# A softmax on ScalarE, zeros by transfer, high parts first, and the last two heads tile by tile in a four-layer transformer kernel

### Which function is being tuned?

```python
def _L2_xattn_ref(q, latent_kv, Wq, Wkv_expand, Wout):
    ...
    qh = qp.reshape(b, sq, NH, HD).transpose(0, 2, 1, 3)      # 16 heads of 32
    ...
    scores = jnp.einsum('bqhd,bkhd->bhqk', qh, kh) * inv_sqrt_d
    causal = jnp.tril(jnp.ones((sq, sk), dtype=bool))
    scores = jnp.where(causal, scores, jnp.finfo(scores.dtype).min)
    attn = jax.nn.softmax(scores, axis=-1)
    out = jnp.einsum('bhqk,bhkd->bqhd', attn, vh)
    out = out.transpose(0, 2, 1, 3).reshape(b, sq, H)
    return out @ Wout.T
...
x = x + _L0_xattn_ref(_layernorm(x, axis=-1), ctx_512, ...)
x = x + _L0_attn_ref(_layernorm(x, axis=-1), ...)
x = x + _L0_ffn_ref(_layernorm(x, axis=-1), ...)
...
```

### What does the change do?

The diff has four parts. In x0, x1 and x3 the output weights get four buffers instead of two, and the last two heads are multiplied tile by tile. Products of tokens take high by high, then the weights' low part, then the tokens' low part, and wait for the latter only there; the latent of a0 and a3 moves to another bank. In x2 VectorE takes the negated maximum alone; ScalarE's exponential reads the bank tile by tile with the maximum as bias and sums in its accumulator, the scale having gone into the queries. The memsets become two transfers from a small tile of zeros, issued early in a1. f2 and f3 are as before.

```diff
-        w2_hi, w2_lo = [[carve_r(512) for _ in range(2)] for _ in range(2)]
+        w2_hi, w2_lo = [[carve_r(512) for _ in range(4)] for _ in range(2)]
...
-            def three(out, parts, k=None, start=True, stop=True):
+            def three(out, parts, start=True, stop=True, first=None):
                 for n, (w, a) in enumerate(parts):
+                    if first and n == 2 * KT:
+                        pe.wait_ge(sem("xn_lo"), KT * (before(first, "xsplit") + 1))
                     m = pe.matmul(out, w, a, start=start and n == 0, stop=stop and n == len(parts) - 1)
                 return m
...
+                def last_outs():
+                    pe.wait_ge(sem("w2_lo"), h0 + H)
+                    for t in range(TT):
+                        for h in (H - 2, H - 1):
+                            for n, (a, w) in enumerate(out_parts):
+                                m = out_part(t, h, a, w, stop=h == H - 1 and n == 2)
+                            if t == TT - 1:
+                                m.then_inc(sem("xout_done"), 1)
+                            elif h == H - 1:
                                 m.then_inc(sem("acc_ready"), 1)
-                    m.then_inc(sem("xout_done"), 1)
...
                     return three(bank[b], [(w[:, k * P:(k + 1) * P], a[:, k, :]) for w, a in
-                                           ((hi, xa_hi), (hi, xf_lo), (lo, xa_hi)) for k in range(KT)])
+                                           ((hi, xa_hi), (lo, xa_hi), (hi, xf_lo)) for k in range(KT)], first=first)
...
-                        from_tokens(3, *chunk(0)).then_inc(sem("latent_ready"), 1)
+                        from_tokens(5, *chunk(0), first=st).then_inc(sem("latent_ready"), 1)
...
                     if h >= 2:
-                        pe.wait_ge(sem("shifted"), h0 + h - 1)
+                        pe.wait_ge(sem("exp_done"), h0 + h - 1)
...
                 def query(g, b):
                     act.wait_ge(sem("q_ready"), q0 + g + 1)
-                    copy(gqn[g], bank[b], "q_got")
+                    act.activation(gqn[g], bank[b], ACT.Identity, scale=ATTN["x2"]["scale"]).then_inc(sem("q_got"), 1)
...
                 def soft(h):
                     act.wait_ge(sem("shifted"), h0 + h + 1)
-                    act.activation(gpr[h % 2], gpr[h % 2], ACT.Exp, scale=ATTN["x2"]["scale"]).then_inc(sem("exp_done"), 1)
+                    if h >= 2:
+                        act.wait_ge(sem("pT_ready"), h0 + h - 1)
+                    for t in range(TT):
+                        m = act.activation(gpr[h % 2][:, t, :], bank[h % 2][:, t * P:(t + 1) * P], ACT.Exp,
+                                           bias=(smax, smax2)[h % 2][:, t:t + 1], accum_out=(ssum, ssum2)[h % 2][:, t:t + 1])
+                    m.then_inc(sem("exp_done"), 1)
...
+                def largest_of(h):
+                    dve.wait_ge(sem("s_ready"), h0 + h + 1)
+                    dve.tensor_reduce((smax, smax2)[h % 2], bank[h % 2].rearrange("p (t k) -> p t k", t=TT), AX.X, ALU.max,
+                                      negate=True).then_inc(sem("shifted"), 1)
+                def divided(h):
+                    dve.wait_ge(sem("exp_done"), h0 + h + 1)
+                    inverse = (sinv, sinv2)[h % 2]
+                    then(dve.reciprocal(inverse, (ssum, ssum2)[h % 2]))
+                    dve.tensor_tensor(gpr[h % 2], gpr[h % 2], spread(inverse.unsqueeze(2), [P, TT, P]), ALU.mult
+                                      ).then_inc(sem("normed"), 1)
                 for h in range(H + 2):
                     if h < H:
-                        if h >= 2:
-                            dve.wait_ge(sem("pT_ready"), h0 + h - 1)
-                        shift(h0, h, h % 2, gpr[h % 2])
+                        largest_of(h)
...
                     if 1 <= h <= H:
-                        normalise(h0, h - 1, gpr[(h - 1) % 2])
+                        divided(h - 1)
...
+            def clear():
+                z = zerob[:, :].bitcast(F32)
+                for i, t in enumerate((kv, kvT)):
+                    pool.dma_start(t[:, :].rearrange("p (n c) -> p n c", c=256),
+                                   z[:, None, :].broadcast_to([P, B * NK * DC // 256, 256])
+                                   ).then_inc(sem(f"cleared{i}"), 16)
...
                     raw_part(0)
+                    if st == "a1":
+                        clear()
...
-            def clear():
-                for t in (kv, kvT):
-                    pool.memset(t[:, :], 0.0).then_inc(sem("cleared"), 1)
```

More of the change, by code:

```diff
@@ L349, in program @@
         assert at[0] <= turned_at
-        soft = sb("soft", [P, 4 * TT])
-        smax, smax2, ssum, sinv = [soft[:, i * TT:(i + 1) * TT] for i in range(4)]
+        soft = sb("soft", [P, 6 * TT])
+        smax, smax2, ssum, ssum2, sinv, sinv2 = [soft[:, i * TT:(i + 1) * TT] for i in range(6)]
         at[0] = turned_at
@@ L855, in head @@
                     if h == 0:
-                        pe.wait_ge(sem("xn_lo"), KT * (before(st, "xsplit") + 1))
+                        pe.wait_ge(sem("xn_hi"), KT * (before(st, "xsplit") + 1))
                     else:
@@ L859, in head @@
                     three(bank[4][:, :], [(w[:, k * P:(k + 1) * P], a[:, k, :]) for w, a in
-                                          ((wq1_hi, xr_hi), (wq1_hi, xf_lo), (wq1_lo, xr_hi)) for k in range(KT)]
-                          ).then_inc(sem("first_ready"), 1)
+                                          ((wq1_hi, xr_hi), (wq1_lo, xr_hi), (wq1_hi, xf_lo)) for k in range(KT)],
+                          first=st if h == 0 else None).then_inc(sem("first_ready"), 1)
                 def big(h):
@@ L980, in out_weights, with out_part @@
                               ).then_inc(sem("w2_ready"), 1)
+                def out_part(t, h, a, w, start=False, stop=False):
+                    return pe.matmul(acc[t][:, :], a[:, t, h // 2, :, :, h % 2].rearrange("p b s -> p (b s)"), w[h % 4],
+                                     start=start, stop=stop)
+                out_parts = ((qc_hi, w2_hi), (qc_lo, w2_hi), (qc_hi, w2_lo))
                 def out(h):
                     pe.wait_ge(sem("w2_lo"), h0 + h + 1)
-                    for n, (a, w) in enumerate(((qc_hi, w2_hi), (qc_lo, w2_hi), (qc_hi, w2_lo))):
-                        closing = h == H - 1 and n == 2
+                    for n, (a, w) in enumerate(out_parts):
                         for t in range(TT):
-                            m = pe.matmul(acc[t][:, :], a[:, t, h // 2, :, :, h % 2].rearrange("p b s -> p (b s)"), w[h % 2], start=h == n == 0,
-                                          stop=closing)
-                            if closing and t < TT - 1:
+                            m = out_part(t, h, a, w, start=h == n == 0)
+                    m.then_inc(sem("xout_done"), 1)
[3 more added lines that the diff above has]
+                        for h in (H - 2, H - 1):
+                            for n, (a, w) in enumerate(out_parts):
+                                m = out_part(t, h, a, w, stop=h == H - 1 and n == 2)
+                            if t == TT - 1:
+                                m.then_inc(sem("xout_done"), 1)
+                            elif h == H - 1:
                                 m.then_inc(sem("acc_ready"), 1)
-                    m.then_inc(sem("xout_done"), 1)
                 if xi:
@@ L1014, in latent_xattn @@
                 pe.wait_ge(sem("ctx_lo"), g0 + GROUPS)
[L1015 to L1021, removed]
-                    out(h)
+                out_weights(2)
+                for h in range(H - 2):
+                    if h + 3 < H:
+                        out_weights(h + 3)
+                    out(h)
+                if st == "x3":
+                    pe.wait_ge(sem("w2_lo"), h0 + H - 1)
+                    pe.wait_ge(sem("wstat_done"), stats_before("f3"))
+                    pe.matmul(bank[2][:, 0:8], ones, wpart[:, 0:8], start=True, stop=True
+                              ).then_inc(sem("wtotal_ready"), 1)
+                last_outs()
             def roped(st):
@@ L1029, in roped, with from_tokens @@
                 mask = maskb[:, int(ATTN[st]["mask"] == "causal"), None, :].broadcast_to([P, TT, P])
-                def from_tokens(b, hi, lo):
+                def from_tokens(b, hi, lo, first=None):
                     return three(bank[b], [(w[:, k * P:(k + 1) * P], a[:, k, :]) for w, a in
-                                           ((hi, xa_hi), (hi, xf_lo), (lo, xa_hi)) for k in range(KT)])
+                                           ((hi, xa_hi), (lo, xa_hi), (hi, xf_lo)) for k in range(KT)], first=first)
                 def from_latent(b, hi, lo, c=(c_hi, c_lo)):
@@ L1149, in out @@
                     m.then_inc(sem("out_done"), 1)
-                pe.wait_ge(sem("xn_lo"), KT * (before(st, "xsplit") + 1))
+                if st == "a1":
+                    pe.wait_ge(sem("xn_lo"), KT * (before(st, "xsplit") + 1))
+                else:
```

(49 more changed lines are left out.)

### Where does the old version spend its time?

How to read it: one execution, slowest core, us unless ns; L and a number is a source line. 1 busy time by engine, 2 the same in 40 slices (tenths; PEclk the granted TensorE clock), 3 DMA queues, 4 the chain that set the end, 5 groups by cost and what they waited for, 6 DMA issues and landing times.

```text
span 2535.2 us, 35356 instructions
## 1 busy us (share of the span) xinstructions
PE 2321.0 (92%) x13163; PEld 1944.3 (77%) x13173; DVE 1569.6 (62%) x2598; ACT 1156.2 (46%) x2070; POOL 1089.6 (43%) x857
## 2 busy tenths in 40 slices
PE   7999998998997999999799697699779999988996
PEld 6899976886885779997688576578558999867883
DVE  5677735565226777773677766724654777447777
ACT  3477632443332346665244354234334666533433
POOL 2455513442444755552255407757211555224430
PEclk9999999999999999999899799899889999999999
DMA  7422221221333221215133153222033122332320
GB/s 255 162 100 92 90 70 37 64 62 38 99 91 146 92 71 67 83 35 199 47 118 108 64 175 100 67 68 87 26 145 125 67 67 67 130 105 88 104 86 17
DMA packets 85901, 235.62 MB, mean 93 GB/s; under 512 B 8836, under 2 KB 26244, under 8 KB 77425
## 3 DMA queue, kind: packets, MB, share of 16 engines
q1 hardware_dynamic: 75520, 186.82, 22.2%
q0 software_dynamic: 10224, 46.69, 5.5%
HBM read 211.43 MB, written 22.05 MB: 92 GB/s over the span
## 4 chain that ended last, share of the span: by engine, by line
PE 58%; DVE 25%; issue 9%; ACT 7%; DMA 2%; POOL 1%; ACTq 0%; SPq 0%; DVEq 0%; POOLq 0%
PE banks L778 12%; DVE arena L2340 8%; PE bank L778 8%; PE banks L1412 5%; DVE arena_r L2447 5%; PE bank L987 5%; PE bank L1145 5%; ACT arena_r L1608 3%; PE bank L1437 2%; PE banks L1116 2%; PE bank L1371 2%; PE banks L1131 2%; PE banks L1130 2%; ACT arena L1626 2%; PE banks L1100 2%
## 5 line engine op out<-in xcount | busy, mean ns | idle before, releaser
L2954 POOL TENSOR_TENSOR arena<-arena 128x1024 f32<-128x1024 f32 x192 | 364.1, 1896 | 427.4 <-DVE arena L2344 427.4
L778 PE MATMUL bank<-arena_r 128*128 128x256 f32 (+1 forms) x2731 | 444.4, 307 | 4.3 <-POOL arena_r L3018 2.5
L778 PEld LDWEIGHTS bank<-arena_r 128*128 128x128 f32 x2731 | 366.3, 190 | 24.7 <-issue 4.9
L1608 ACT ACTIVATE arena_r<-bank 128x512 fp32r<-128x512 f32 x446 | 262.8, 594 | 220.4 <-PE bank L945 169.6
L2447 DVE TENSOR_TENSOR arena_r<-bank,arena_r 128x512 fp32r<-128x512 f32 x384 | 263.6, 687 | 38.5 <-ACT arena_r L1608 37.8
L1608 ACT ACTIVATE arena<-banks 128x512 f32<-128x512 f32 (+4 forms) x277 | 158.4, 575 | 274.3 <-PE banks L778 78.3
L778 PE MATMUL banks<-arena_r,kv_r 128*128 128x512 f32 x768 | 256.1, 414 | 1.3 <-DVE arena L2400 1.3
L1626 ACT ACTIVATE arena<-banks,arena 128x1024 f32<-128x1024 f32 x192 | 214.4, 1117 | 77.0 <-DVE arena L2340 74.5
L778 PE MATMUL banks<-arena_r 128*128 128x512 f32 (+1 forms) x917 | 236.2, 396 | 13.7 <-DVE xnT_r L2328 5.7
L2340 DVE TENSOR_REDUCE arena<-banks 128x1 f32<-128x1024 f32 x192 | 234.6, 1222 | 2.6 <-PE banks L778 1.0
L945 PE MATMUL bank<-const,arena 128*128 128x128 f32 x1536 | 229.6, 272 | 5.2 <-DVE kvT_r L2335 2.5
(11 more groups left out here) (322 smaller groups left out, 4405.0 us busy)
## 6 DMA issues: line engine op xcount, KB each, us to landing
arena_r<-kvx SPq DMA_DIRECT2D x32, 1024.0 KB, 5.1
kvx<-arena_r SPq DMA_DIRECT2D x8, 2048.0 KB, 6.6
wo<-in_o_a SPq DMA_DIRECT2D x64, 256.0 KB, 2.7
wq_pair<-in_o_x SPq DMA_DIRECT2D x48, 320.0 KB, 3.7
wq<-in_q_a SPq DMA_DIRECT2D x48, 256.0 KB, 2.7
wq_pair<-in_q_x SPq DMA_DIRECT2D x16, 704.0 KB, 4.1
wq_pair<-in_q_x SPq DMA_DIRECT2D x8, 1216.0 KB, 5.5
arena<-in_q_x SPq DMA_DIRECT2D x8, 1216.0 KB, 5.5
```

Of the source, the lines that this page charges most:

```text
L778: m = pe.matmul(out, w, a, start=start and n == 0, stop=stop and n == len(parts) - 1)
L1608: act.activation(out, in_, ACT.Copy).then_inc(sem(name), 1)
L2954: pool.tensor_tensor(probs[n % 4], probs[n % 4], xinv[n % 4].broadcast_to([P, LK]), ALU.mult).then_inc(sem("normed_x"), 1)
```

### What were the times without the change?

| | before |
|---|---|
| median of three runs | 2542.78 us |
| the profiled execution's own time, and its span | 2536.99 us, 2535.2 us |
| mean granted clock of TensorE | 0.965 |
| busy: TensorE, VectorE, ScalarE, GpSimd | 2321.0, 1569.6, 1156.2, 1089.6 us |
| chain that ended last | PE 58%, DVE 25%, issue 9%, ACT 7% |
| maximum over a head's scores (L2617, VectorE), mean of 80 | 689 ns |
| GpSimd's two memsets of zeros in a1 | 6.93 us each, from 1424.3 us |
| first product of a2 on TensorE | 1649.77 us |

### What happened to the run time?

Faster: a run takes 1.5% less time than it did.

The kernel takes 2503.36 us (median of four runs, 2502.90 to 2504.89) against 2542.55 us (four runs, 2541.93 to 2548.71): a ratio of 0.9848, 95% interval 0.9831 to 0.9865, or 39 us less. The forecast was 2518 us, with a range down to 2508.

What follows compares the result with a forecast made beforehand. The prediction took TensorE to become the limit in x2, once VectorE's softmax passes were cut. Gains of 16 + 6.5 + 5 = 27 us, cut to 25 for queueing on ScalarE, gave 2518 us, range 2508 to 2535.

Steps and rivals of the forecast that it cites:

- the sum: Whole kernel: 16 us in x2, 6.5 us in x0, x1 and x3, 5 us at seven stages; 27 us, cut to 25.
- lie behind GpSimd's work in a1, off the path: In a1: the memsets of zeros are not on the path, so changing them was given no gain.
- 16 us in x2: In the third cross-attention: of TensorE's 20.7 us without work, 16 come back through the softmax change.
- 6.5 for the last heads: End of x0, x1 and x3: last tiles close 1.4 us apart instead of 0.23, saving 2.2 us three times.
- 5 for the high parts: TensorE's first product waits 1.41 us for low parts; starting with high ones brings about 0.7 us at seven stages.
- cut to 25: Whole kernel: the 27 us of summed gains, reduced to 25 us for queueing on ScalarE.
- The mechanism: In x2: VectorE's softmax, four 0.69 us passes a head, ends TensorE's waits; the change takes two passes away.
- TensorE alone would be the limit: In x2: ScalarE needs some 2.3 us a head, under TensorE's 2.5 us, so TensorE becomes the limit.
- The bound by GpSimd: In x2: more gain hardly possible; GpSimd, rounding weights, has 8.2 us to spare before needing ScalarE's parts for the next stage.
- The way to the other side: Before a1: issuing 8192 pieces takes GpSimd some 36 us, a1 starts about 20 us late; 2550 us; slower 0.06.

### Why was the prediction wrong, and where it was right?

The kernel took 2503.4 us where 2518 was forecast, from 2542.6. The largest part of the gain lies where it was forecast, in x2, by the softmax on ScalarE (12.5 us); what carried the time below the range was a term that the sum left out.

**The main cause of the gain beyond the forecast: the memsets of zeros were on the path.** The forecast said that they "lie behind GpSimd's work in a1, off the path", and so gave them nothing in the sum. That is true of GpSimd: after them it did no more than issue three transfers until 1529.7 us, and their output is needed a stage later. But it looks only at who waits for the memsets. It does not ask whom they stop: while GpSimd wrote zeros, from 1424.3 to 1438.1 us, a VectorE multiplication of 26 columns took 10.01 us; with the zeros by transfer it takes 0.18, and a1 takes 212.1 us for 224.3. With the memsets put back alone, a1 took 224.5 us, the multiplication 10.32 and the kernel 2513.0 us, against 2503.4; with the transfers alone in the kernel before, a1 took 215.0. This term is 9 to 12 us in a1. How much of it reaches the whole time is less sharp: 6 to 10 us by the whole-kernel measurements, with other stages moving by 3 us between executions.

**The sum.** The forecast was 16 us in x2, 6.5 for the last heads and 5 for the high parts, cut to 25. Outside a1 the two traces differ by 21.9 us, near the 25, but not term by term: x2 and a2 gave 16.3 together, x0, x1 and x3 8.9, and the other stages together took 3.3 more, where the high parts should have gained. With a1's 12.1 it is the 34 us between the traces.

The Trainium skill, "SBUF — State Buffer", section "SBUF: two separate sides", says that VectorE and GpSimd contend for one pair of SBUF ports, which is an exclusive lock: a GpSimd operation takes it, or a VectorE operation that is in a two-port mode or has two inputs in SBUF (the latter only against a GpSimd operation that reads SBUF), and whichever starts first keeps it for its whole instruction. The trace agrees that VectorE stands until GpSimd is done (10.01 us, ending with the memset), and that not every VectorE instruction does: a 0.69 us subtraction that reads PSUM and two reductions of 0.23 and 0.19 us ran during the first memset. In a2's norm it also agrees on the single instruction: two VectorE operations there last 1.19 and 1.18 us for some 0.16, each up to the end of one GpSimd operation. For the memsets it does not agree that one instruction is the measure: with each memset cut into 16 pieces, one begun every 0.47 us, the wait was 11.50 us. That a port is what both contend for is the page's account; the runs show only the standing and its end, and no run shows in which mode the multiplication ran.

**x2, forecast 16 us.** The mechanism was right: VectorE's four passes a head ended TensorE's waits (17.9 us for the division in x2's loop before, 7.3 after), and two of them fewer shortened the stage. The size was too large: x2 became 12.5 us shorter. Of the 20.7 us that TensorE stood without work in x2's loop, 16 were to come back, and 10.5 did; it was also busy 1.9 us less. That a2 gave 3.8 us more, so that both together come to 16.3, is luck beside the forecast: of those 3.8 us, 0.8 are the transpositions with a shorter wait for the tokens' parts, 1.7 a higher clock at a2's first matmuls and 0.7 a norm that GpSimd stops less. With VectorE's softmax put back alone x2 took 107.7 us for 95.9, a2 about 3 us more, and the kernel 9 us (by the ratios) to 13.6 us (by the medians) more; how the softmax brings about a2's part is not shown. The forecast that TensorE alone would be the limit holds between heads that need no output product (2.43 us from one transposition at 1566.93 us to the next at 1569.36); it missed that, once in four heads, VectorE stands for ScalarE's part of the mixed output, 16.2 us in four waits, and holds up divisions that are due, 1.2 us in one such place. That reading rests on the trace alone. The bound by GpSimd was rightly placed: its first operation for a2's weights, which had 8.2 us to spare, now ends 0.9 us before TensorE starts.

**Last heads tile by tile, forecast 6.5 us.** x0 and x3, whose own part of the change is this with the four buffers, are 2.5 and 3.1 us shorter. All four traces with the last heads tile by tile show x0 at 391.0 to 391.6 us and x3 at 386.2 to 386.3; the two with the old order show 393.5 and 393.8, 389.0 and 389.4. In x0 the statistics end 1.9 us behind TensorE's last matmul, where it was 4.2. x1, which also starts with the high parts, is 3.3 us shorter at a like clock (0.86 and 0.85 in its first 21 us). The forecast was right, and a little small; what the buffers alone bring was not tried.

**High parts first, forecast 5 us.** The wait fell from 1.41 to 0.69 us, as forecast, at the first matmuls of a0, f1, x2, a2 and a3 (1.44 before in a3). It is not to be found as 5 us in the stages: f0 is 1.4 us shorter, a0 and a3 are not (at the same clock of 0.84 in its first 21 us, a0 took 220.4 us before and 221.2 with the memsets put back), and the spread of a stage between executions is larger than 0.7 us: the eight matmuls that begin a0 took 3.78 us in one trace with the new order and 2.14 in another. A gain of its own is not shown.

**The way to the other side**, GpSimd issuing 8 MB of zeros in 8192 pieces for 36 us, did not come: the two issues took 1.73 and 1.70 us, the transfers landed after 19.2 and 32.8 us, and GpSimd stood idle for 15.9 us afterwards.

### What carries over to other kernels?

An instruction for whose output nobody waits can still be on the critical path, through another engine that it stops: look, beside its producers and consumers, at what the other engine's instructions take while it runs, and distrust a tiny operation that lasts microseconds. A list of waits doesn't show such a stop, since it is booked as busy; the same line's duration in the other trace, or the longest of a group against its median, does. Here a transfer took over GpSimd's long fill at no cost that a stage shows; a stretch in which VectorE has nothing due would be another place for it, which was not tried.

### What was not expected of the hardware?

- Two memsets of 128x8192 on GpSimd held one VectorE SBUF-to-SBUF multiplication for 10.01 us across the boundary between them, and 32 memsets of 128x512 for 11.50 us. GpSimd's tensor operations, also one behind the other, let VectorE in at the end of each: in a2's norm they lengthened operations of some 0.16 us to 1.19 us, in x2 a multiplication of 0.69 us to 1.29 us at most. What makes the difference was not tried.
- The forecast feared that the time to issue a GpSimd transfer goes by the pieces that the code cuts. It did not: 4096 pieces of 1 KB took 1.73 us to issue, 128 rows 0.57 us. GpSimd's queue counts 2080 packets more than before for the two transfers of 4 MB, about 4 KB each.
- The same code of a0 took 220.4 us in one trace and 223.5 in another, at a granted clock of 0.84 and 0.71 over its first 21 us.
